# Transposes in place of products with the identity and with a selecting matrix, in an eight-stage transformer kernel

### Which function is being tuned?

```python
def _layernorm(x, axis=-1, eps=1e-05):
    m = jnp.mean(x, axis=axis, keepdims=True)
    v = jnp.var(x, axis=axis, keepdims=True)
    return (x - m) / jnp.sqrt(v + eps)

    x = x + _L0_attn_a_ref(_layernorm(x), ...)   # delta rule: l2norm of q, k; gated mix; norm of the heads
    x = x + _L0_ffn_ref(_layernorm(x), ...)      # 16-head softmax attention with rope, rmsnorm, experts, rmsnorm
    x = x + _L0_attn_b_ref(_layernorm(x), ...)   # causal softmax attention, 16 heads of 8
    x = x + _L0_ffn_ref(_layernorm(x), ...)
    x = x + _L1_attn_a_ref(_layernorm(x), ...)   # band attention (window 16) with one global token
    x = x + _L1_ffn_ref(_layernorm(x), ...)      # 8 experts, top 2
    x = x + _L1_attn_b_ref(_layernorm(x), ...)   # windows of 64 with global tokens
    x = x + _L1_ffn_ref(_layernorm(x), ...)
```

### What was edited?

Every product of TensorE that only copies a block turned by 90 degrees (its second factor is the identity) becomes a transpose with the same operands. The products that pick the 4 weight sums of a token out of 128 context rows, with the 128 x 4 matrix `sum_sel`, become whole 128 x 128 transposes into `mi`, and VectorE's reciprocal reads its 16 columns there at a stride of 32 (`mi[:, HD::32]`). The constant `sum_sel` and its load are gone. Calls concerned in one execution: 32 in the layernorms, 16 in the RMS norms, 64 picks and 64 spreads in the four sum-dividing attention passes (causal, band and rope twice), 8 in the delta stage's l2 norms and 20 in its mix. The order of the calls, the signals and the fills stay as they were.

```diff
-    sel = np.zeros((P, J))
-    for j in range(J):
-        sel[DK * j + HD, j] = 1.0
-    c["sum_sel"] = sel
...
# norm_spread, and with ln_y the same in norm
-                    m = mm(mi[:, t * P:(t + 1) * P], rs_y[:, t:t + 1].broadcast_to([P, P]), ident[:, :])
+                    m = pe.transpose(mi[:, t * P:(t + 1) * P], rs_y[:, t:t + 1].broadcast_to([P, P]), ident[:, :])
...
# sum_weights, in attend and in attend_band
-                        m = mm(mi[:, t * J:(t + 1) * J], cs[:, g % 2, t * P:(t + 1) * P], late["sum_sel"])
+                        m = pe.transpose(mi[:, t * P:(t + 1) * P], cs[:, g % 2, t * P:(t + 1) * P], ident[:, :])
...
# spread_sums, in attend and in attend_band
-                        m = mm(mi[:, t * P:(t + 1) * P], rx[:, t, :], ident[:, :])
+                        m = pe.transpose(mi[:, t * P:(t + 1) * P], rx[:, t, :], ident[:, :])
...
# solve
-                        m = mm(s1[:, x, t * P:(t + 1) * P], rs_x[:, x * NT + t, :], ident[:, :])
+                        m = pe.transpose(s1[:, x, t * P:(t + 1) * P], rs_x[:, x * NT + t, :], ident[:, :])
...
# mix
-                        m = mm(six[2 + c][:, t * P:(t + 1) * P], coef_x[:, c * NT + t, :], ident[:, :])
+                        m = pe.transpose(six[2 + c][:, t * P:(t + 1) * P], coef_x[:, c * NT + t, :], ident[:, :])
...
-                    m = mm(mi[:, t * P:(t + 1) * P], rs_xm[:, t, :], ident[:, :])
+                    m = pe.transpose(mi[:, t * P:(t + 1) * P], rs_xm[:, t, :], ident[:, :])
...
# VectorE, invert_sums, in attend and in attend_band
-                    dve.reciprocal(rc.rearrange("p t j -> p (t j)"), mi[:, 0:NT * J]).then_inc(sig["rc_step"], 1)
+                    dve.reciprocal(rc.rearrange("p t j -> p (t j)"), mi[:, HD::32]).then_inc(sig["rc_step"], 1)
```

More of the change, by code:

```diff
@@ L263 @@
 MASKS = ("causal_qk", "causal_kq", "band_qk", "band_kq")
-LATE_CONSTS = ("win_wmask", "win_away", "win_heads", "win_weight", "win_bcast", "sum_sel", "spread", "split_cols", "rope_cos", "rope_sin", "head_mask", "lower_rank")
+LATE_CONSTS = ("win_wmask", "win_away", "win_heads", "win_weight", "win_bcast", "spread", "split_cols", "rope_cos", "rope_sin", "head_mask", "lower_rank")
 EARLY_CONSTS = ("head_mean", "head_block", "head_sel", "level0_T", "levels", "chunk_causal_T", "stat_sel")
@@ L678, in norm @@
                 for t in range(NT):
-                    m = mm(mi[:, t * P:(t + 1) * P], ln_y[:, t:t + 1].broadcast_to([P, P]), ident[:, :])
+                    m = pe.transpose(mi[:, t * P:(t + 1) * P], ln_y[:, t:t + 1].broadcast_to([P, P]), ident[:, :])
                 m.then_inc(sig["ln_rstd"], 1)
```

### What did one profiled run look like?

How to read it: one execution, slowest core, us unless ns; L and a number is a source line. 1 busy time by engine, 2 the same in 40 slices (tenths; PEclk the granted TensorE clock), 3 DMA queues, 4 the chain that set the end, 5 groups by cost and what they waited for, 6 DMA issues and landing times.

```text
span 988.0 us, 10305 instructions; the slowest of 8 cores (978.8 to 988.0 us)
## 1 busy us (share of the span) xinstructions
PE 872.1 (88%) x3983; PEld 481.7 (49%) x3983; DVE 457.9 (46%) x899; ACT 324.0 (33%) x488; POOL 96.6 (10%) x112
## 2 busy tenths in 40 slices
PE   5788889838999898999899979799899989888998
PEld 2577754423454434565345443476444445543443
DVE  1165533263874353762387435363343236744322
ACT  1353202201456202443245620444311235434021
POOL 0064500020000001000000000100100032100000
PEclk7877955866999797998699979899799997779999
DMA  7930000000000000000000000200000000000000
GB/s 190 263 107 1 2 0 1 1 0 0 1 1 1 1 0 1 1 1 1 0 1 1 1 1 0 86 1 1 0 1 0 1 0 1 2 1 0 1 0 11
DMA packets 10550, 16.83 MB, mean 17 GB/s; under 512 B 4034, under 2 KB 7108, under 8 KB 9988
## 3 DMA queue, kind: packets, MB, share of 16 engines
q1 hardware_dynamic: 10500, 16.16, 5.7%
HBM read 15.89 MB, written 0.26 MB: 16 GB/s over the span
## 4 chain that ended last, share of the span: by engine, by line
PE 66%; DVE 11%; issue 5%; ACT 4%; POOL 1%; POOLq 0%; ACTq 0%; DVEq 0%; PEldq 0%
PE banks L644 64%; DVE work L1592 4%; ACT work L2030 1%; ACT L2030 1%; POOL work L2405 1%; PE banks L748 1%; DVE hT L1470 0%; DVE delta L1922 0%; ACT sq L2030 0%; POOLq L607 0%; PE banks L914 0%; ACT km L2030 0%; DVE work L1802 0%; PE banks L1039 0%; DVE qs L1585 0%
## 5 line engine op out<-in xcount | busy, mean ns | idle before, releaser
L2030 ACT ACTIVATE work<-banks 128x512 f32<-128x512 f32 (+8 forms) x266 | 176.0, 680 | 303.7 <-PE banks L644 296.8
L644 PE MATMUL banks<-work,weights 128*128 128x512 f32 (+3 forms) x440 | 218.7, 626 | 7.1 <-DVE work L1802 2.3
L644 PE MATMUL banks<-delta 128*128 128x128 f32 (+7 forms) x700 | 120.7, 359 | 19.8 <-DVE delta L1922 5.9
L644 PEld LDWEIGHTS banks<-work,weights 128*128 128x128 f32 (+2 forms) x440 | 82.8, 198 | 108.9 <-issue 92.4
L1592 DVE TENSOR_REDUCE work<-banks 128x1 f32<-128x512 f32 (+3 forms) x192 | 113.3, 620 | 33.1 <-PE banks L644 32.4
L644 PEld LDWEIGHTS banks<-delta 128*128 128x128 f32 (+2 forms) x700 | 91.1, 223 | 48.3 <-issue 27.9
L644 PE MATMUL banks<-km,qs 128*128 128x512 f32 (+5 forms) x224 | 94.2, 449 | 7.8 <-DVE work L1592 2.7
L1860 DVE TENSOR_TENSOR work<-work,banks 128x512 f32<-128x512 f32 x64 | 44.0, 688 | 100.5 <-ACT work L2030 76.9
L644 PE MATMUL banks<-hT,weights 128*128 128x512 f32 x156 | 81.2, 629 | 3.2 <-ACT work L2030 2.4
L644 PE MATMUL banks<-qa,km 128*128 128x512 f32 (+5 forms) x256 | 72.2, 375 | 0.4
L644 PE MATMUL banks<-work 128*32 128x512 f32 (+8 forms) x778 | 69.7, 417 | 2.7 <-ACT work L2030 2.5
(11 more groups left out here) (249 smaller groups left out, 879.2 us busy)
## 6 DMA issues: line engine op xcount, KB each, us to landing
weights<-in_mo_gate SPq DMA_DIRECT2D x1, 2048.0 KB
weights<-in_mo_up SPq DMA_DIRECT2D x1, 2048.0 KB
weights<-in_mo_down SPq DMA_DIRECT2D x1, 2048.0 KB, 8.3
weights<-in_ff_w SPq DMA_DIRECT2D x1, 1024.0 KB
delta<-in_de_taps SPq DMA_DIRECT2D x1, 768.0 KB, 6.6
delta<-in_levels SPq DMA_DIRECT2D x1, 320.0 KB, 5.9
delta<-in_band_qk SPq DMA_DIRECT2D x1, 320.0 KB
delta<-in_band_kq SPq DMA_DIRECT2D x1, 320.0 KB
```

The costliest lines, as they stand in the source:

```text
L644: return pe.matmul(o, lhsT, rhs, start=start, stop=stop, skip_group_check=True)
L2030: return act.activation(o, i, fn, **k)
```

### How long did it take before?

| | before |
|---|---|
| time, median of 3 runs | 989.81 us (988.56 to 991.29) |
| the profiled execution's own time | 989.88 us |
| span of its slowest core (core 1) | 988.0 us |
| spans of the 8 cores | 978.8 to 988.0 us |
| granted TensorE clock, mean, by core | 0.872 to 0.887 (core 1: 0.872) |
| TensorE matmuls (PE) | 872.1 us busy, 88% of the span, 3,983 instructions |
| TensorE weight loads (PEld, beside PE) | 481.7 us, 49% |
| VectorE (DVE) | 457.9 us, 46% |
| ScalarE (ACT) | 324.0 us, 33% |
| GpSimd (POOL) | 96.6 us, 10% |
| chain that ended last | PE 66%, DVE 11%, issue 5%, ACT 4% of the span |

### What happened to the run time?

The edit saved 4.2% of the run time.

| | before | after |
|---|---|---|
| time, median | 989.59 us (988.56 to 991.29, 4 runs) | 948.4 us (947.93 to 948.52, 4 runs) |
| ratio | | 0.9578, 95% interval 0.9563 to 0.9592 |
| spans of the 8 cores | 978.8 to 988.0 us | 933.9 to 946.5 us |
| granted TensorE clock, mean of the 8 cores, profiled execution | 0.880 | 0.905 |
| PE busy, instructions (slowest core) | 872.1 us, 3,983 | 826.9 us, 3,779 |

The kernel became 41.2 us faster, more than twice the 18.6 us of the prediction, and lies outside its range. The 204 changed calls are 204 instructions fewer.

What follows compares the result with a forecast made beforehand. TensorE, 88% busy, was taken to bound the kernel where the change acts. Savings of 6.5, 3, 3.6, 2 and 6.5 us, together about 21 us, less 2 us, gave 971 us, between 958 and 983 us.

Steps and rivals of the forecast that it cites:

- the clock as a loss: Whole kernel: 2 us taken off the gain of about 21 us for later ScalarE waits and the clock.
- a fall of the clock: Idler TensorE keeps another 60 us stretch at 1.2 GHz; kernel ends about 998 us; slower by over 0.3%: 0.06.
- The size of the calls: Each group of four calls gets cheaper by about 0.35 us (pick) to 0.55 us (spread) at full clock.
- the layernorms: Eight layernorm spreads cost 13.46 us together; half, about 6.5 us, goes, all of it on the path.
- The share of the attention loops: Inside attention loops, 12 picks and 12 spreads save 11 us of TensorE, 60% counted, or 6.5 us.
- The delta stage: Seven groups of four calls in the delta stage, partly hidden, save 2 us.
- The strided reciprocal: VectorE's reciprocal after the picks has the same 16 elements and should cost nothing more.

### Why was the prediction wrong?

The outcome: the kernel went from 989.6 to 948.4 us, where 971 us (958 to 983) was forecast. The direction and the price of the calls were right; the clock was taken the wrong way. The main cause of the 41 us has two parts. Some 24 to 27 us are TensorE time of the shorter calls, for which the prediction's sum had about 21 us. The other 14 to 20 us come from the clock: TensorE spent less time at 1.2 GHz. This is shown by giving the kernel before and the changed kernel the same additional dummy products in their waits. That brought both to the same mean granted clock (0.919 and 0.920), and the distance between them shrank from 41 to 27 us in time and, in the profiled executions, from 44 to 24 us in the mean span of the cores. And the dummy products alone, with nothing transposed, made the kernel before 19 us faster (989.6 to 970.7 us).

- **The step that failed: the clock as a loss.** The prediction took 2 us off "for later waits on ScalarE and for the clock", and named a fall of the clock as the way to a slower kernel. The clock rose instead, from 0.880 to 0.905 as the mean of the cores, and added 14 to 20 us. The prediction took it that less work would leave TensorE less active. In the causal stage the granted clock went from 0.93 to 1.00 and the stage from 90.9 to 81.9 us on one core, and on the others alike; 4.4 us of that is the value of the change at the full clock. A likely reason is that these calls stand in chains between VectorE and ScalarE steps, and that after the change the chain, and with it the thin stretch, is over sooner. No run isolates this reason.
- **The size of the calls was right.** Four products that spread a reciprocal take 1.16 us, four transposes 0.66 us; for a pick of weight sums 0.95 and 0.60 us. For the layernorms 6.5 us was forecast and VectorE's waits there fell by 6.4 us (14.2 to 7.8 us). Where nothing but one layernorm changed and the clock was full on both sides, in the first expert stage that holds no attention, the stage on one core went from 98.75 to 98.23 us.
- **The share of the attention loops was sized too low.** 60% of 11 us, or 6.5 us, was counted as saved, since VectorE's maxima were thought to end last at times. Kernels that differ in the loops' transposes alone are 3.1 us apart in the causal stage, at the full clock, 2.0 us in the band stage (1.00 and 0.98), and 3.0 us in each rope stage at nearly the same clock (0.94 and 0.95): about 11 us, so next to all of it was on the path.
- **The delta stage too.** 2 us were forecast; its median over the cores went from 215.4 to 210.1 us, at a clock between 0.70 and 0.74 on both sides, one layernorm's spread of 0.5 to 1 us included. At the lower clock a saving counts about double: a layernorm's spread went from 2.08 to 1.11 us there, and from 1.16 to 0.65 us at the full clock.
- **The clock's part does not stay where the edit is.** With the transposes in the loops alone the kernel took 964.9 us, with those outside the loops alone 957.7 us. They gain 25 and 32 us, 57 together, where the whole gains 41. The excess fits stretches at 1.2 GHz that either of them removes: at the end of the band stage, the same instructions on TensorE took 7.78 us before and 5.31 us when only the loops ahead of them had been made shorter.
- **The strided reciprocal** cost nothing: VectorE's busy time is 457.9 us before and 457.6 us after.

With 204 calls turned into transposes the mean granted clock rose from 0.880 to 0.905, and whole groups of transposes in the loops ran with the granted clock at 1.00, four in 0.60 us. In its page "TensorE: Matmul & The Clock Gate", Part 4, the Trainium skill says that the full clock does not engage for transposes. By that rule the clock would have fallen; for the kernel as a whole this case's trace does not agree. Whether a single transpose holds the clock up less than a product did is not settled. With a bfloat16 dummy product ahead of each transpose, which puts back an estimated 48% of the length, the kernel took 964.2 us at a mean clock of 0.900 over its executions, against 0.903 for the changed kernel. In the two rope stages, where every transpose stayed, the clock then fell from 0.945 to 0.917 and 0.925.

What stays open is which change of a stretch turns its clock. Making the norms' waits longer by 0.42 us each on VectorE, 5.9 us in all, cost 5.1 and 6.4 us, so over the whole kernel no loss through the clock can be seen. The two rope stages alone became 2.6 and 2.4 us longer for 1.3 us of added waits, at a clock of 0.924 and 0.930 in place of 0.945.

### What carries over to other kernels?

Where float32 data is only turned or spread through the identity, a transpose is one instruction for two and about 0.1 us shorter per call at the full clock; count it in full wherever TensorE or a chain through it sets the end. In a kernel whose granted clock is below 1 in chains of short steps, do the sum twice, once at the clock of before and once with those stretches at the full clock, as the range has to hold both. To tell the parts apart, compare stages in which both kernels show a granted clock of 1.00, or bring both to the same clock with dummy products and take the distance again.

### What did the runs show of the hardware?

The clock of a stretch is not set by its own instructions alone. In the kernel with transposes in the loops alone, all cores had the same instructions in the windowed attention stage, whose code is that of the kernel before; four took 78.7 us and four took 82.6 us. Before, the eight cores took 82.6 to 88.0 us there. Windows of that stage, core 0 and core 6:

```profile
786.92:865.66 78.74, 64.96 (x484) 38.98 (x483) 50.79 (x104) 39.59 (x70) 17.85 (x32) 0.93 0.00 1
```

```profile
783.41:865.96 82.55, 70.50 (x484) 42.82 (x483) 50.81 (x105) 39.69 (x70) 17.85 (x32) 0.86 0.00 1
```

The granted clock is 0.93 on the one and 0.86 on the other, worth 3.8 us in 80. A difference of that size in one stage of one profile, where the clock differs too, says nothing about an edit.
